# Latent attention: the causal mask of a diagonal score tile is split between a 256-column mask product and the spare rows of the second score product

## The chip, the cores and the metric

The kernel runs on one core of a Trainium2 chip. The metric is the device time in microseconds of one execution. A profiled execution gives the trace; TensorE's matmuls are called PE in it and its weight loads PEld, VectorE is DVE, ScalarE is ACT, GpSimd is POOL, and SPq and ACTq are DMA issues by SyncE and ScalarE.

## The reference

The program is a small two-block network on `x` of shape (4, 1024, 256): windowed attention, a block with latent attention and a mixture of experts, rotary attention, and a second mixture of experts. The change touches latent attention alone. Cut to what matters, per batch b of 4 with t = 1024, H = 16 heads of D = 64:

```python
q = (x @ Wq).reshape(b, t, H, D)                  # 32 columns without, 32 with rotary embedding
ckv = x @ Wkva                                    # 32 latent columns, 32 rotary columns shared by all heads
kv = (kv_latent @ Wkvb).reshape(b, t, H, NOPE)
k = concat([kv, rope(k_rope)]);  v = concat([kv, 0])
att = einsum('bhqd,bhkd->bhqk', q, k) / sqrt(D)
att = where(tril(ones((t, t))), att, -inf)        # causal mask
y = einsum('bhqk,bhkd->bhqd', softmax(att), v)
out = y.reshape(b, t, H * D) @ Wo
```

## The kernel before

The program is five phases one after the other; the latent phase is `latent_attention`, from about 389 to 1543 us of the span. Its work is written out by hand for each engine and ordered by `LatentPlan`; engines meet at semaphores.

The queries are multiplied beforehand by the key projection, so that keys and values are the 32 latent columns and the keys are shared by all heads. A step m (64 of them, 16 per batch) handles four heads and two query tiles of 128, t = 0 and 1, at tile `pos` and `7 - pos` with `pos = m % 16 // 4`. So a step always has 9 units: one for each key tile up to and including the diagonal one, over both query tiles. The last unit of each query tile (unit `pos` and unit 8) is the diagonal one, where the causal mask applies. Two units make a pair s, which shares one buffer `S2[s % 2]` of two PSUM banks: a bank per unit, 512 columns, 4 heads x 128 queries, with the 128 keys on the partitions.

**Scores** (`score(u)`, L1640 to L1660). The f32 accuracy is made of high and low parts in fp32r. A unit is `KK` x `QA`, 128 rows (high keys by high and low queries, L1657), and then `KL` x `QB`, 65 rows (L1659): rows 0 to 63 of `KL` are the low parts of the keys, row 64 is all ones, and row 64 of `QB` is the row maximum of each query, negated. So the second product also subtracts the maximum. In a diagonal unit a bf16 product of the identity with `maskT`, -1e30 where the key lies behind the query, comes first and starts the accumulation (L1655), over all 512 columns, with `maskT` repeated for the four heads.

**Around the scores.** ScalarE takes the exponential of a pair twice, into `Phi` in fp32r (L1486) and in place in f32 (L1490); VectorE subtracts the two into `Plo` (L1252); TensorE multiplies `Phi` and `Plo` with the values, four products of 256 columns per unit (`weigh`, L1670), four units behind (`LAG`). The first score product of pair s waits for the subtraction of pair s - 2, as they share `S2`. ScalarE copies the finished outputs out of PSUM (L1498).

**Row maxima.** For step m + 1 and m + 2, `maximum` (L1633 and L1637) computes the scores a second time with queries on the partitions and high parts only, in chunks of up to 512 columns, also with a bf16 mask product ahead on the diagonal; VectorE reduces each chunk (L1240). The maxima are turned and go through DRAM into row 64 of `QB` (`max_down`, L1476 to L1480, issued by ScalarE).

**Also in the stage**: the query projection for step m + 3 (L1585), GpSimd's rotation of the queries and keys (L1374 to L1383, L1354 to L1357), output normalisation (L1390, L1396), the layer norm of the next batch on VectorE (L1184 to L1214), and every fourth step the output product (L1600).

**The head of the stage.** SyncE issues the loads in this order (L1101 to L1111): norm weights, two query weight tables, rotary weights, `wkva`, `cos`, `sin`, the mask table into `R[:, 1, 0, 0:P]`, output weights and `pairs`, and then swaps, stores and loads of the first queries and keys. VectorE fills constants (L1178 to L1180), the third being row 64 of `KL`, and then waits for the mask table to cast it to `maskT` (L1270), ahead of the first `query_low`. GpSimd waits for `cos` and `sin` and rotates query 0, the keys of batch 0 in halves, and query 1. `R` is otherwise used only from the first normalisation on.

Of the kernel before, what the change touches and what calls it, by code (L numbers as in the profile page):

```python
# [7 lines left out]
F32 = mybir.dt.float32  # L8
BF16 = mybir.dt.bfloat16
F32R = mybir.dt.float32r  # L10
# [4 lines left out]
P = 128  # L15
B, T, C = 4, 1024, 256
TT = T // P
# [939 lines left out]
def latent_attention(nc, sems, X, Ud, ROWSd, ident, identb, causal, eps, W, K, nxt):  # L957
    L = LatentPlan()
    UNITS, LAG = L.UNITS, L.LAG
    with ExitStack() as ctx:  # L960
        def sb(name, shape, dt=F32):
            return ctx.enter_context(nc.sbuf_tensor("l_" + name, shape, dt))

        def signal(name):
            return sems.enter_context(nc.semaphore("l_" + name))
# [9 lines left out]
        maskT = sb("maskT", [P, P], BF16)  # L975
# [1 line left out]
        cb, sbias = nxt.scale, nxt.bias  # L977
        st, mv, std, rstd, minus_half = nxt.local()
        rT = sb("rT", [P, 2, KC, TT, P])
        KK, KL = sb("KK", [P, 2, T], F32R), sb("KL", [65, 2, T], F32R)  # L980
        V = sb("V", [P, 2, TT, 192], F32R)
        QA, QB = sb("QA", [P, 4, 4, 2, P], F32R), sb("QB", [65, 4, 4, 2, P], F32R)
        qs = sb("qs", [P, 2, 2, 2, 2 * P], F32R)
        rp, rps = sb("rp", [P, 2, 2, P]), sb("rps", [P, 2, 2, P])
        Phi, Plo = sb("Phi", [P, 3, 2, 4, P], F32R), sb("Plo", [P, 3, 2, 4, P], F32R)
# [2 lines left out]
        R = sb("R", [P, 2, 2, 2 * P])  # L988
# [19 lines left out]
        consts, prepared, weights = (signal(n) for n in ("consts", "prepared", "weights"))  # L1008
# [9 lines left out]
        filled, freed_a, freed_v = signal("filled"), signal("freed_a"), signal("freed_v")  # L1018
        qact, turned, roped = (signal(n) for n in ("qact", "turned", "roped"))
        inverse, normal, yhigh, ylow = signal("inverse"), signal("normal"), signal("yhigh"), signal("ylow")  # L1020
        wlow = signal("wlow")
        qswap, qstored, mstored, mready = ([signal(f"{n}{i}") for i in range(2)]
                                           for n in ("qswap", "qstored", "mstored", "mready"))
        sstored, sready, rstored, rready = ([signal(f"{n}{i}") for i in range(2)]
# [28 lines left out]
        def _(sp):  # L1053
# [50 lines left out]
            for k in range(KC):  # L1104
                sp.dma_start(wp[:, k, :, 1, :], W["l_wrope"][k]).then_inc(pload, 16)
            sp.dma_start(wkva[:, :, :], W["l_wkva"]).then_inc(pload, 16)
            for dst, src in ((cos, K["l_cos"]), (sin, K["l_sin"])):
                sp.dma_start(dst[:, :, :], src).then_inc(tload, 16)
            sp.dma_start(R[:, 1, 0, 0:P], K["causalT"]).then_inc(mload, 16)
# [12 lines left out]
            for m in range(L.FIRST, L.LAST + 1):  # L1122
                d, c, r = m + 3, m - 1, m - 2
                b, ls = m // 16 + 1, m % 16
# [45 lines left out]
                if m % 16 == 2 and m > 16:  # L1170
                    b = m // 16 - 1
# [5 lines left out]
        def _(v):  # L1177
            v.memset(V[:, :, :, 0:64].bitcast(F32), 1.0).then_inc(consts, 1)  # L1178
            v.memset(V[:, :, :, 128:192].bitcast(F32), 1.0).then_inc(consts, 1)
            v.memset(KL[64:65].bitcast(F32), 1.0).then_inc(consts, 1)  # L1180
            def stats1(b, t):
                if t == 0:
                    v.wait_ge(xload, 16 * b)
                v.bn_stats(st[:, t, :], xb[:, t, :]).then_inc(stat1, 1)  # L1184
# [89 lines left out]
            for m, i in steps:  # L1274
# [15 lines left out]
                if L.is_step(m) and m // 16 + 1 < B:  # L1290
                    b, ls = m // 16 + 1, m % 16
# [24 lines left out]
        def _(g):  # L1316
# [50 lines left out]
            def rope_queries(n):  # L1367
                x, y = rp[:, n % 2], rps[:, n % 2]
                hi = qs[:, n % 2, 0, 1, :].rearrange("p (t q) -> p t q", t=2)
                lo = qs[:, n % 2, 1, 1, :].rearrange("p (t q) -> p t q", t=2)  # L1370
                settle(roped, n + 1)
                g.wait_ge(qswap[n % 2], 32 * (n // 2 + 1))
                g.wait_ge(qact, 2 * n + 1)
                g.tensor_tensor(x, x, two(cos, n), ALU.mult).then_inc(turned, 1)  # L1374
                g.tensor_tensor(y, y, two(sin, n), ALU.mult).then_inc(turned, 1)
                g.wait_ge(turned, 4 * n + 2)
                g.tensor_tensor(x, x, y, ALU.add).then_inc(turned, 1)
                if n >= 2:
                    g.wait_ge(qstored[n % 2], 64 * (n // 2))
                g.wait_ge(turned, 4 * n + 3)  # L1380
                g.tensor_copy(hi, x).then_inc(turned, 1)
                g.wait_ge(turned, 4 * n + 4)
                g.tensor_tensor(lo, x, hi.bitcast(F32), ALU.subtract).then_inc(roped, 1)  # L1383
# [9 lines left out]
            def outputs_low(r):  # L1393
# [2 lines left out]
                g.tensor_tensor(outputs(r, Ylo), normalized(r), outputs(r, Yhi).bitcast(F32), ALU.subtract)\  # L1396
                    .then_inc(ylow, 1)

            g.wait_ge(tload, 32)
            rope_queries(0)  # L1400
            for half in range(2):
# [5 lines left out]
            for m, i in steps:  # L1407
# [6 lines left out]
                if L.is_step(m) and m // 16 + 1 < B:  # L1414
                    b, ls = m // 16 + 1, m % 16
# [15 lines left out]
        def _(a):  # L1431
# [42 lines left out]

            def max_down(n):
                a.wait_ge(mstored[n % 2], 16 * (n // 2 + 1))  # L1476
                if n >= 4:
                    a.wait_ge(scored, UNITS * (n - 3))
                a.dma_start(QB[64:65, n % 4].bitcast(F32),
                            MD[n % 2:n % 2 + 1].rearrange("o (t h) q -> o h t q", t=2)).then_inc(mready[n % 2], 16)  # L1480
# [42 lines left out]
            for m, i in steps:  # L1523
# [19 lines left out]
                if L.is_step(m) and m // 16 + 1 < B:  # L1543
                    b, ls = m // 16 + 1, m % 16
# [4 lines left out]
        def _(pe):  # L1549
# [91 lines left out]
            def score(u):  # L1641
                m, t, k, diagonal = L.unit(u)
                b, s = m // 16, u // 2
                bank = S2[s % 2][:, u % 2 * HALF:(u % 2 + 1) * HALF].rearrange("p (h q) -> p h q", h=4)
                if u % UNITS == 0:
                    pe.wait_ge(mready[m % 2], 16 * (m // 2 + 1))
                    if m % 16 == 0:
                        pe.wait_ge(klo, 2 * b + 2)
                        pe.wait_ge(freed_v, L.after("piece", (b, L.VALUE)))
                if u == 0:  # L1650
                    pe.wait_ge(wlow, 2)
                if u % 2 == 0 and s >= 2:
                    pe.wait_ge(lowered, s - 1)
                if diagonal:
                    pe.matmul(bank, identb[:, :], maskT[:, None, :].broadcast_to([P, 4, P]), start=True,  # L1655
                              stop=False, skip_group_check=True)
                pe.matmul(bank, KK[:, b % 2, k * P:(k + 1) * P], QA[:, m % 4, :, t, :], start=not diagonal,  # L1657
                          stop=False, skip_group_check=diagonal)
                pe.matmul(bank, KL[:, b % 2, k * P:(k + 1) * P], QB[:, m % 4, :, t, :], start=False, stop=True,  # L1659
                          skip_group_check=diagonal).then_inc(scored, 1)  # L1660

            def weigh(u):
# [29 lines left out]
            for n in range(L_PAIRS):  # L1692
                mm = pe.matmul(S2[n // 4][:, n % 4 * C:(n % 4 + 1) * C], pairs[:, n, :], won[:, n, :],
                               start=True, stop=True)
            mm.then_inc(prepared, 1)
            pe.wait_ge(consts, 4)
            for m, i in steps:
                u = m * UNITS + i
                if L.is_step(m):
# [1218 lines left out]
def build(nc, w, k, out, upto=5):  # L2918
    with ExitStack() as ctx:
        def sb(name, shape, dt=F32):  # L2920
# [15 lines left out]
        phases = [  # L2936
            lambda sems: windowed_attention(nc, sems, X, MODT, ROWS, ident, identb, mask, causal, eps, w, k, nxt),
            lambda sems: latent_attention(nc, sems, X, U, ROWS, ident, identb, causal, eps, w, k, nxt),
            lambda sems: experts(nc, sems, "m0", X, U, MODT, ROWS, ident, identb, eps, w, k, None, nxt),
            lambda sems: rope_attention(nc, sems, X, MODT, ROWS, ident, identb, causal, eps, w, k, nxt),  # L2940
# [16 lines left out]
def tables():  # L2957

    f = np.float32
    i = np.arange(P)  # L2960
    k = {"ident": np.eye(P, dtype=f)}
    k["causal"] = np.where(i[None, :] <= i[:, None], 0, MASKED).astype(f)
    q = 32 * np.arange(2)[None, :, None] + i[:, None, None] % 32
    off = i[None, None, :] - q
    k["pen"] = np.where((off >= 0) & (off < WINDOW), 0, MASKED).astype(f)
    k["hot"] = (i[None, None, :] % WINDOW == q).astype(f)
    k["parity"] = (i[:, None] // A_DH % 2 == np.arange(2)[None, :]).astype(f)

    k["causalT"] = np.ascontiguousarray(k["causal"].T)

    t = np.arange(T, dtype=f)

    def angles(theta, d):
        freqs = (1.0 / f(theta) ** (np.arange(0, d, 2, dtype=f) / f(d))).astype(f)
        a = np.repeat(freqs, 2)[:, None] * t[None, :]
        sign = np.where(np.arange(d) % 2 == 0, -1, 1)[:, None]
        return np.cos(a.astype(np.float64)), np.sin(a.astype(np.float64)) * sign

    c, s = angles(100000.0, ROPE)
    k["l_cos"], k["l_sin"] = (np.tile(x, (4, 1)).reshape(P, TT, P).astype(f) for x in (c, s))  # L2980
    c, s = angles(10000.0, C)
    scale = C ** -0.25
    km = lambda a: np.ascontiguousarray((a * scale).astype(f).reshape(KC, P, T).transpose(1, 0, 2))
    k["rcos"], k["rsin"] = km(c), km(s)
    for name, M in (("m0", MOE0), ("m1", MOE1)):
        E = M["experts"]
        e = np.arange(E)
        k[name + "_lower"] = np.broadcast_to((e[None, :] < e[:, None]).astype(f), (P, E, E)).copy()
    return k
# [71 lines left out]
```

## Time and profile before

| | us |
|---|---|
| median of 3 runs | 2640.64 |
| lowest, highest run | 2635.53, 2642.32 |
| profiled execution, its own time | 2641.81 |
| its span | 2640.0 |
| TensorE busy, of the span | 2412.7 |
| VectorE busy | 1796.9 |
| ScalarE busy | 1348.8 |
| GpSimd busy | 927.3 |
| mean granted TensorE clock, of full speed | 0.962 |

The span runs from the first to the last instruction of the trace; a run's time has about 1.8 us more. Times of instructions are microseconds from the span's start. Matmuls are pipelined and their ends are modelled: the start of one and the start of the next tell what one costs, the durations overlap.

### The profile page before, as it was taken

How to read it: one execution, taken by the hardware profiler on the slowest of the kernel's cores; microseconds unless marked ns; L12 is line 12 of the kernel's file. 1: busy time of each engine (PE TensorE's matmuls, PEld its weight loads, DVE VectorE, ACT ScalarE, POOL GpSimd, SP SyncE). 2: the span in 40 equal slices, each digit the busy share in tenths (PEclk: the TensorE clock that was granted, in tenths of full speed). 3: DMA queues.
4: the chain of work that ended last, by engine and by line, in shares of the span. 5: the costliest groups of instructions: out<-in, count | busy, mean ns of one | idle time of the engine just before them, and what ended most of it. 6: DMA issues, size and time to landing. Idle time of an engine off the chain costs nothing. (4 is left out here: it accounts for less than half of the span.)

```text
span 2640.0 us, 45233 instructions
## 1 busy us (share of the span) xinstructions
PE 2412.7 (91%) x16852; PEld 1983.4 (75%) x16852; DVE 1796.9 (68%) x3056; ACT 1348.8 (51%) x2031; POOL 927.3 (35%) x1046
## 2 busy tenths in 40 slices
PE   7999868999999999999999969999768888999998
PEld 5777655777777777777777758888657776888887
DVE  6888864886778767876777646666466657666664
ACT  5666533766666666665666733333234434332322
POOL 1233333464446354645444331212346641001000
PEclk8999988999999999999999979999879998999999
DMA  4011114433343334333433243332301104121221
GB/s 140 27 35 52 30 39 124 123 104 105 98 137 101 104 105 143 96 101 102 134 109 106 62 131 103 102 105 74 110 26 35 35 29 132 44 75 35 81 57 41
DMA packets 193802, 223.80 MB, mean 85 GB/s; under 512 B 37400, under 2 KB 157232, under 8 KB 189936
## 3 DMA queue, kind: packets, MB, share of 16 engines
q1 hardware_dynamic: 191792, 220.38, 28.3%
q8 instruction: 135, 2.21, 0.3%
q10 hardware_dynamic: 1792, 0.53, 0.1%
q14 instruction: 83, 0.68, 0.1%
HBM read 150.95 MB, written 55.73 MB: 78 GB/s over the span
## 5 line engine op out<-in xcount | busy, mean ns | idle before, releaser
L1240 DVE TENSOR_REDUCE l_negmax<-l_mx 128x1 f32<-128x512 f32 (+3 forms) x608 | 394.4, 654 | 131.7 <-PE l_mx L1637 130.5
L1486 ACT ACTIVATE l_Phi<-l_s 128x1024 fp32r<-128x1024 f32 x288 | 295.1, 1025 | 182.5 <-PE l_s L1659 176.0
L1252 DVE TENSOR_TENSOR l_Plo<-l_s,l_Phi 128x1024 fp32r<-128x1024 f32 x288 | 350.1, 1216 | 15.5 <-ACT l_s L1490 15.1
L1670 PE MATMUL l_o<-l_Phi,l_V 128*128 128x256 f32 x1152 | 307.0, 288 | 6.6 <-ACT l_Osb L1498 2.3
L1657 PE MATMUL l_s<-l_QA,l_KK 128*128 128x512 f32 x576 | 280.3, 487 | 27.2 <-DVE l_Plo L1252 23.5
L1670 PE MATMUL l_o<-l_Plo,l_V 128*128 128x256 f32 x1152 | 300.2, 282 | 0.0
L1490 ACT ACTIVATE l_s<-l_s 128x1024 f32<-128x1024 f32 x288 | 295.0, 1024 | 0.0
L2786 ACT ACTIVATE m_hidhi<-m_h 128x512 fp32r<-128x512 f32 x168 | 106.2, 632 | 359.5 <-DVE m_h L2635 359.5
L1637 PE MATMUL l_mx<-l_KK,l_QA 128*128 128x512 f32 (+3 forms) x768 | 271.7, 394 | 6.5 <-DVE l_negmax L1240 2.7
L1670 PEld LDWEIGHTS l_o<-l_Phi,l_V 128*128 128x128 f32 x1152 | 219.6, 191 | 40.4 <-issue 29.1
L1659 PE MATMUL l_s<-l_QB,l_KL 65*128 65x512 f32 x576 | 229.3, 398 | 0.0
L1670 PEld LDWEIGHTS l_o<-l_Plo,l_V 128*128 128x128 f32 x1152 | 219.1, 190 | 13.2
L1390 POOL TENSOR_TENSOR l_Osb<-l_Osb,l_R 64x512 f32<-64x512 f32 x128 | 164.0, 1281 | 138.8 <-DMA l_R<-l_rd 133.3
L2888 PE MATMUL m_a<-m_wdhi,m_hidhi 128*128 128x256 f32 x672 | 194.1, 289 | 1.1 <-DVE m_hidlo L2639 1.1
L2639 DVE TENSOR_TENSOR m_hidlo<-m_h,m_hidhi 128x512 fp32r<-128x512 f32 x168 | 122.5, 729 | 105.7 <-ACT m_hidhi L2786 105.7
L2888 PE MATMUL m_a<-m_wdhi,m_hidlo 128*128 128x256 f32 x672 | 190.1, 283 | 0.0
L2888 PE MATMUL m_a<-m_wdlo,m_hidhi 128*128 128x256 f32 x672 | 189.8, 282 | 0.0
L1374 POOL TENSOR_TENSOR l_rp<-l_rp,next_store 128x256 f32<-128x256 f32 x64 | 47.0, 734 | 341.1 <-DMA l_rps<-l_rp 340.7
L2792 ACT ACTIVATE m_sg<-m_g 128x512 f32<-128x512 f32 x168 | 99.5, 592 | 123.6 <-PE m_g L2875 123.4
L1637 PEld LDWEIGHTS l_mx<-l_KK,l_QA 128*128 128x128 f32 x768 | 141.6, 198 | 24.8 <-issue 6.5
L1657 PEld LDWEIGHTS l_s<-l_QA,l_KK 128*128 128x128 f32 x576 | 110.8, 192 | 58.2 <-DVE l_Plo L1252 42.7
L2635 DVE TENSOR_TENSOR m_h<-m_u,m_sg 128x512 f32<-128x512 f32 x168 | 116.1, 691 | 39.5 <-PE m_u L2875 17.6
(469 smaller groups left out, 6383.9 us busy)
## 6 DMA issues: line engine op xcount, KB each, us to landing
l_qd<-l_qs SPq DMA_DIRECT2D x256, 128.0 KB, 2.4
l_QA<-l_qd SPq DMA_DIRECT2D x64, 512.0 KB, 3.5
l_QB<-l_qd SPq DMA_DIRECT2D x64, 256.0 KB, 4.3
l_R<-l_rd SPq DMA_DIRECT2D x128, 128.0 KB, 2.9
m_spread<-m_combs SPq DMA_DIRECT2D x62, 256.0 KB, 5.1
m_spread<-m_combs SPq DMA_DIRECT2D x124, 128.0 KB, 4.9
xs<-next_store SPq DMA_DIRECT2D x32, 256.0 KB, 2.0
l_rps<-l_rp SPq DMA_DIRECT2D x128, 64.0 KB, 1.9
```

The lines of the kernel that those rows point to most:

```text
L1240: v.tensor_reduce(negmax[:, n % 2, at + h0:at + h1], piece_of(number, chunk), AX.X, ALU.max, negate=True).then_inc(reduced, 1)
L1252: v.tensor_tensor(Plo[:, s % 3].rearrange("p u h q -> p (u h q)"), S2[s % 2][:, :], Phi[:, s % 3].rearrange("p u h q -> p (u h q)").bitcas ...
L1390: g.tensor_tensor(Osb[rows, r % 3, :, 0:2 * P], Osb[rows, r % 3, :, odd * 2 * P:(odd + 1) * 2 * P], R[rows, r % 2], ALU.mult).then_inc(nor ...
L1486: a.activation(Phi[:, s % 3].rearrange("p u h q -> p (u h q)"), S2[s % 2][:, :], ACT.Exp, scale=L_D ** -0.5).then_inc(exped, 1)
L1490: a.activation(S2[s % 2][:, :], S2[s % 2][:, :], ACT.Exp, scale=L_D ** -0.5).then_inc(exped, 1)
L1637: mm = pe.matmul(bank[:, h - h0, :], QA[:, n % 4, h, t, :], KK[:, b % 2, k0 * P:k1 * P], start=not diagonal, stop=(h == h1 - 1), skip_grou ...
L1657: pe.matmul(bank, KK[:, b % 2, k * P:(k + 1) * P], QA[:, m % 4, :, t, :], start=not diagonal, stop=False, skip_group_check=diagonal)
L1659: pe.matmul(bank, KL[:, b % 2, k * P:(k + 1) * P], QB[:, m % 4, :, t, :], start=False, stop=True, skip_group_check=diagonal).then_inc(scor ...
L1670: mm = pe.matmul(O[:, odd * 2 * P:(odd + 1) * 2 * P].rearrange("p (j q) -> p j q", j=2), V[:, b % 2, k, 64 - 64 * odd:192 - 64 * odd], src ...
L2635: v.tensor_tensor(h[:, n % 2, :], Ub[n % 2][:, :], sg[:, n % 2, :], ALU.mult).then_inc(mul, 1)
L2639: v.tensor_tensor(hidlo[:, n % 3, :], h[:, n % 2, :], hidhi[:, n % 3, :].bitcast(F32), ALU.subtract).then_inc(low, 1)
L2888: mm = pe.matmul(acc[q // 2][:, (q % 2) * C:(q % 2 + 1) * C], x[:, n % 3, q * P:(q + 1) * P], w[:, j, :], start=(j == 0 and q % 2 == 0 and ...
```

## The change

In diagonal units the mask product covers only queries 0 to 63 of each tile: 4 blocks of 64 columns instead of 4 of 128. For queries 64 to 126 the mask comes out of the second score product, which in diagonal units uses 128 rows instead of 65. Rows 65 to 127 of `KL` hold rows 64 to 126 of the causal table (-1e30 where the key lies behind that query), repeated for each key tile; rows 65 to 127 of `QB` hold a shifted identity, with a one in column 64 of row 65, column 65 of row 66, and so on, repeated for each head and query tile. Query 127 masks nothing. In other units the product uses rows 0 to 64 as before.

The table `l_edge` (64 x 2 x 128 floats) is loaded into spare space in `R` after `wkva` and ahead of `cos`. GpSimd copies it into `KL[64:128]` (2048 elements per partition; row 64 becomes the ones, and VectorE's memset of that row is gone) and into `QB[64:128]` for all four buffers (4096 elements per partition), before it rotates query 0. ScalarE's first load into row 64 of `QB` and TensorE's unit 0 wait for both copies.

```diff
-        KK, KL = sb("KK", [P, 2, T], F32R), sb("KL", [65, 2, T], F32R)
+        KK, KL = sb("KK", [P, 2, T], F32R), sb("KL", [P, 2, T], F32R)
-        QA, QB = sb("QA", [P, 4, 4, 2, P], F32R), sb("QB", [65, 4, 4, 2, P], F32R)
+        QA, QB = sb("QA", [P, 4, 4, 2, P], F32R), sb("QB", [P, 4, 4, 2, P], F32R)
...
-        wlow = signal("wlow")
+        wlow, eload, edged = signal("wlow"), signal("eload"), signal("edged")
...
             sp.dma_start(wkva[:, :, :], W["l_wkva"]).then_inc(pload, 16)
+            sp.dma_start(R[64:P, 0, :, 0:P], K["l_edge"]).then_inc(eload, 16)
             for dst, src in ((cos, K["l_cos"]), (sin, K["l_sin"])):
...
-            v.memset(KL[64:65].bitcast(F32), 1.0).then_inc(consts, 1)
...
+            g.wait_ge(eload, 16)
+            g.tensor_copy(KL[64:P].rearrange("p b (t k) -> p (b t) k", k=P),
+                          R[64:P, 0, 0, None, 0:P].broadcast_to([64, 2 * TT, P])).then_inc(edged, 1)
+            g.tensor_copy(QB[64:P].rearrange("p d h t q -> p (d h t) q"),
+                          R[64:P, 0, 1, None, 0:P].broadcast_to([64, 32, P])).then_inc(edged, 1)
+            g.wait_ge(edged, 2)
             g.wait_ge(tload, 32)
             rope_queries(0)
...
                 a.wait_ge(mstored[n % 2], 16 * (n // 2 + 1))
+                if n == 0:
+                    a.wait_ge(edged, 2)
...
                 if u == 0:
                     pe.wait_ge(wlow, 2)
+                    pe.wait_ge(edged, 2)
                 if u % 2 == 0 and s >= 2:
                     pe.wait_ge(lowered, s - 1)
+                rows = slice(0, P if diagonal else 65)
                 if diagonal:
-                    pe.matmul(bank, identb[:, :], maskT[:, None, :].broadcast_to([P, 4, P]), start=True,
+                    pe.matmul(bank[:, :, 0:64], identb[:, :], maskT[:, None, 0:64].broadcast_to([P, 4, 64]), start=True,
                               stop=False, skip_group_check=True)
                 pe.matmul(bank, KK[:, b % 2, k * P:(k + 1) * P], QA[:, m % 4, :, t, :], start=not diagonal,
                           stop=False, skip_group_check=diagonal)
-                pe.matmul(bank, KL[:, b % 2, k * P:(k + 1) * P], QB[:, m % 4, :, t, :], start=False, stop=True,
+                pe.matmul(bank, KL[rows, b % 2, k * P:(k + 1) * P], QB[rows, m % 4, :, t, :], start=False, stop=True,
                           skip_group_check=diagonal).then_inc(scored, 1)
...
-            pe.wait_ge(consts, 4)
+            pe.wait_ge(consts, 3)
...
+    k["l_edge"] = np.ones((P // 2, 2, P), f)
+    k["l_edge"][1:, 0], k["l_edge"][:, 1] = k["causal"][P // 2:P - 1], np.eye(P, k=-1)[P // 2:]
```

## Rows read from the trace of the kernel before

**Rows 1.** The head of the profile's page.
```profile
span 2640.0 us, 45233 instructions
```

**Rows 2.** Windows: stretch, its length, busy us of each engine (instructions), granted clock, DMA.
```profile
438.00:1525.00 1087.00, 1041.54 (x6116) 828.02 (x6116) 795.81 (x1277) 725.57 (x977) 519.12 (x579) 0.99 0.36 108
```

**Rows 3.** Tile `l_s`: ns min/median/max, first and last start; then idle before it, times.
```profile
L1657 PE MATMUL l_s<-l_QA,l_KK x576: 389/497/988, 438.2 to 1520.3; 128*128 128x512 f32 x192
...
L1659 PE MATMUL l_s<-l_QB,l_KL x576: 389/398/628, 439.0 to 1520.7; 65*128 65x512 f32 x192
...
L1252 DVE TENSOR_TENSOR l_Plo<-l_s,l_Phi x288: 1206/1215/1226, 444.8 to 1523.1; 128x1024 fp32r<-128x1024 f32 x144
...
  DVE l_Plo L1252: 79.9, 183
```

**Rows 4.** Windows of two neighbouring stretches, columns as above.
```profile
800.40:818.40 18.00, 17.04 (x100) 12.97 (x98) 17.93 (x30) 13.55 (x20) 12.66 (x16) 1.00 0.35 103
818.40:830.40 12.00, 12.00 (x87) 10.98 (x88) 6.64 (x11) 6.09 (x8) 10.93 (x15) 1.00 0.48 135
```

**Rows 5.** Timeline: first and latest mask product on the path walked back.
```profile
438.16 0.65 PE L1655 MATMUL l_s<-l_maskT,identb 128*128 128x512 bf16 x1
...
1520.23 0.39 PE L1655 MATMUL l_s<-l_maskT,identb 128*128 128x512 bf16 x1
```

**Rows 6.** Timeline, TensorE: scores without and with a mask product (start, duration in us).
```profile
801.20 0.40 PE L1657 MATMUL l_s<-l_QA,l_KK 128*128 128x512 f32 x1
801.44 0.40 PE L1659 MATMUL l_s<-l_QB,l_KL 65*128 65x512 f32 x1
...
808.37 0.39 PE L1655 MATMUL l_s<-l_maskT,identb 128*128 128x512 bf16 x1
...
808.82 0.39 PE L1659 MATMUL l_s<-l_QB,l_KL 65*128 65x512 f32 x1
```

**Rows 7.** Timeline, TensorE: masks of the maxima, and value products of 256 columns.
```profile
800.00 0.28 PE L1633 MATMUL l_mx<-causal,identb 128*128 128x256 bf16 x1
800.04 0.48 PE L1637 MATMUL l_mx<-l_KK,l_QA 128*128 128x256 f32 x2
800.37 0.28 PE L1633 MATMUL l_mx<-causal,identb 128*128 128x256 bf16 x1
...
802.02 0.28 PE L1670 MATMUL l_o<-l_Plo,l_V 128*128 128x256 f32 x1
802.14 0.28 PE L1670 MATMUL l_o<-l_Phi,l_V 128*128 128x256 f32 x1
```

**Rows 8.** Timeline of the stage's head.
```profile
391.91 1.76 DVE L1180 MEMSET l_KL<- 1x2048 f32 x1 [0.48 <-issue]
...
393.35 0.42 SPq L1108 DMA_DIRECT2D next_store<-in_l_cos  x1
...
403.87 0.23 DVE L1270 CAST l_maskT<-l_R 128x128 bf16<-128x128 f32 x1 [10.19 <-DMA l_R<-in_causalT]
...
406.66 0.73 POOL L1374 TENSOR_TENSOR l_rp<-l_rp,next_store 128x256 f32<-128x256 f32 x1 [20.38 <-DMA l_rps<-l_rp]
...
421.48 1.19 PE L1637 MATMUL l_mx<-l_KK,l_QA 128*128 128x512 f32 x2 [1.73 <-DMA l_KK<-l_KK]
```

**Rows 9.** DMA issues of the head (KB each, us to landing); windows of 2 us.
```profile
next_store<-in_l_cos SPq DMA_DIRECT2D x1, 512.0 KB, 5.4
...
l_wkva<-in_l_wkva SPq DMA_DIRECT2D x1, 64.0 KB, 3.8
...
398.00:400.00 2.00, 1.97 (x9) 1.51 (x10) 0.00 (x0) 0.00 (x0) 0.00 (x0) 1.00 1.07 305
```

**Rows 10.** GpSimd's groups by line and form: busy us, mean ns.
```profile
L1396 POOL TENSOR_TENSOR l_Ylo<-l_Osb,l_Yhi 128x512 fp32r<-128x512 f32 x64 | 82.4, 1287 | 89.2 <-ACT l_Yhi L1504 88.3
...
L1374 POOL TENSOR_TENSOR l_rp<-l_rp,next_store 128x256 f32<-128x256 f32 x64 | 47.0, 734 | 341.1 <-DMA l_rps<-l_rp 340.7
...
L1381 POOL CAST l_qs<-l_rp 128x256 fp32r<-128x256 f32 x64 | 25.5, 398 | 8.4
```

## The prediction

> **What bounds the kernel now.** I read the page first, for its span [rows 1]: 2640.0 us of an execution of 2641.81, so 1.8 us lie outside the span. It stands 1.2 us above the median of the runs, 2640.64. I make the sum against it and carry the difference over to the median.
>
> Then the windows [rows 2]. The change touches one stage, latent attention, from 389 us on. Its head is loads and projections; from 438 to 1525 us come 64 steps of 9 score units. There TensorE is busy 1041.5 of 1087 us at 0.99 of its clock, VectorE 796, ScalarE 726. The windows make TensorE look like the only bound. The tile view of `l_s` says otherwise [rows 3]: the engine about to touch the score bank stood idle 79.9 us, 183 times, until a subtraction at L1252 was over. Nearly all of that is TensorE waiting to refill a bank. There are 288 pairs of units, so in up to 64% of them TensorE waits for VectorE, 0.44 us each. Modelled ends hide part of such waits in "busy". The loop is scores, two exponentials (L1486, L1490), subtraction (L1252), scores two pairs later.
>
> Two neighbouring windows show both kinds of stretch [rows 4]. From 800.4 to 818.4 us VectorE is busy 17.93 of 18.00 us: here the row maxima, the subtractions and the layer norm of the next batch set the pace. From 818.4 to 830.4 us TensorE is busy all 12.00 us and VectorE 6.64.
>
> To count, I stepped back through the timeline from the stage's last subtraction (starts 1523.10), going each time to whichever was later, the instruction before on the same engine or the one that released it, and reckoning a matmul over when the next could start. Of the 1085 us passed, about 565 lie on TensorE, 350 on VectorE, 88 on ScalarE, 40 on GpSimd. This path holds 81 of the 128 mask products, the first at 438.16, the latest at 1520.23 [rows 5]; by how large a gap I call a wait, it is 77 to 88. The mask at 808.37 is one that it passes by.
>
> **The mask product.** Each of the 64 steps has two diagonal units, and each has a bf16 mask product of 512 columns. With it, mask start to KL start takes 808.82 - 808.37 = 0.45 us; without it KK start to KL start takes 801.44 - 801.20 = 0.24 us [rows 6]. So the mask costs 0.21 to 0.22 us, its 512 columns at 2.4 GHz.
>
> For 256 columns the nearest row is the mask of the maxima at L1633, bf16 ahead of f32 as well. With two 256-column products behind it, it repeats after 0.37 us; such a product alone takes 0.12 (802.02 to 802.14), so this mask costs 0.13 [rows 7]. All of it is little more than 256 columns at 2.4 GHz, so the f32 weight load behind a mask of this width is still covered. I take 0.12, a saving of 0.10 us per diagonal unit. The bounds: 0.08, with 0.13 against 0.21, and 0.11, half of today's cost.
>
> **What else changes on TensorE.** The KL product has 128 rows instead of 65 in diagonal units. KK's pass has 128 rows and KL's 65, and both have the same shortest duration, 389 ns [rows 3]; rows don't cost time. I cost it at nothing. The wait on `edged` before unit 0 is at 438 us, 25 us behind even the slowest copies below; the one at ScalarE's first load of a row of maxima lies after the first maxima, which start at 421 us [rows 8].
>
> **How much reaches the end.** If every mask were on the path: 128 x 0.10 = 12.8 us. By the path I walked: 81 x 0.10 = 8.1 us, and a path that I shorten can only be overtaken by another, so this is nearer a ceiling. From below: where TensorE waits for VectorE anyway a shorter mask may just lengthen the wait; 105 of 288 pairs have no such wait, 0.36 x 12.8 = 4.7 us. A waiting pair isn't lost for sure, since VectorE's row maxima themselves wait for TensorE and move forward with it. I take the middle, 6.4 us. What is late next is L1252 behind the row maxima.
>
> **The head.** Added: one load of 64 KB, two GpSimd copies (64 x 2048 and 64 x 4096) and four waits. Removed: VectorE's memset of one row, 1.76 us. VectorE next waits until 403.87 for the mask table, so removing it gives nothing.
>
> The load sits ahead of cos, sin, the mask table and the output weights, all of which shift by one issue (0.42 us for cos [rows 8]). cos takes 5.4 us from issue to landing, because the DMA engines are full: from 398 to 400 us their share is 1.07 at 305 GB/s [rows 9]. So the issue is hidden behind the queue, and the 64 KB cost what they take at 305 GB/s, 0.2 us. GpSimd starts on a swap that queues behind those loads, and VectorE's first cast on the table, so I charge 0.2 us.
>
> The copies: the load is issued at about 393.3. The one before it (also 64 KB) took 3.8 us to land and the one after it 5.4, so 397.1 to 398.8 [rows 8, 9]. GpSimd's cast of 256 elements per partition takes 398 ns, 1.55 ns an element: 6144 elements make 9.5 us. Its two-input operation takes 734 ns for 256 and 1287 for 512, 2.16 ns an element and 0.18 fixed; with that fixed part the cast is 0.85 ns an element and the two copies take 5.6 us. At the two-input rate they take 13.6 [rows 10]. GpSimd is idle for 20.4 us up to 406.66, when the swap lands, and then works through rope, keys and rope in this order; the first maxima at 421.48 wait for the doubled keys [rows 8]. With 5.6 to 9.5 us the copies end between 402.7 and 408.3; I take 405, hidden. Without that cover they delay everything one for one: 1.6 us at the slow end of the cast, and 398.8 + 13.6 = 412.4, 5.7 us late, at the two-input rate.
>
> **Sum.** -6.4 + 0.2 = -6.2 us: 2641.8 becomes 2635.6 for a profiled execution, 2640.6 becomes 2634.4 for the median.
>
> **Rivals.**
> - *All of it arrives.* TensorE really is the bound and VectorE follows it everywhere. For it: 1041.5 of 1087 us busy in the steps. Against it: the 183 waits and the full VectorE window. -12.6 us, 2628.0.
> - *Next to nothing arrives.* Either the VectorE loop takes nearly all of it (below 3 us), or the copies run at the two-input rate and give 5.7 of 6.4 back. For it: masks in windows like 800.4 to 818.4; the copy has a broadcast input that no row shows. 2638 to 2641, centre 2640.
> - *Slower: the mask's output in pieces.* The product now writes four runs of 64 floats with gaps. L1633 writes two runs of 128 with gaps at no visible price, and no row has runs of 64. If the pass took twice today's 512-column one, 0.43 us, each diagonal unit would lose 0.21: 17 us over the 81 on the path, 27 over all, 2657 to 2667. It decides once the 256-column pass costs 0.32 us: 81 x 0.10 = 8 us.
>
> The Trainium skill (PSUM — Partial Sum Buffer, Specifications) has a rule for this last one: an output pattern that isn't contiguous slows matmuls significantly. By that rule alone the forecast would end on the slow side; the L1633 rows speak against it for runs of 128, and by the 8-byte lines that the page names, 64 floats would be whole lines too.
>
> **Chances and range.** What a measurement of this kernel can tell from no change is 0.3%, 7.9 us: faster means below 2632.7, slower above 2648.6. Forecast (a gain of 3.5 to 9.5 us) 0.48, of which 0.08 beyond 7.9; all arrives 0.20; next to nothing 0.22; slower by the pattern 0.07; the rest 0.03, split 0.02 same and 0.01 slower. Faster 0.28, same 0.64, slower 0.08. The forecast's own range is 2631 to 2637. The 8-in-10 range reaches down over all-arrives to 2627.5 and up to 2641.5, over next-to-nothing; outside are the slow case (0.08), some 0.06 of all-arrives and some 0.04 of next-to-nothing.
>
> **What the profile of the changed kernel would show.** Mask start to KL start 0.35 us in an undisturbed diagonal unit; KL's load and pass as before with 128 rows; two GpSimd copies between 397 and 408 us and rope at 406.7 to 407; stage steps ending 6 us earlier in all; more idle before L1657 until L1252 than 79.9 us if the gain is swallowed. Wrong would be: a mask pass of 0.3 us or more, copies over 10 us, or the stage shorter by under 3 or over 10 us.

## The result, and the profile after

| | before | after |
|---|---|---|
| median, us | 2641.48 (6 runs) | 2628.57 (6 runs) |
| lowest, highest | 2635.53, 2644.17 | 2624.28, 2632.34 |
| profiled execution, its span | 2641.81, 2640.0 | 2632.34, 2630.3 |

The ratio is 0.9957, with a 95% interval from 0.9946 to 0.9968: 11.4 us faster (8.5 to 14.3). The forecast was 2634.4 within 2627.5 to 2641.5, a gain of 6.2 us, and "within 0.3%" as the likeliest of the three. The time lies in the range, but below the forecast's own 2631 to 2637 and next to the 2628.0 of "all of it arrives"; the kernel is faster by 0.43%, which had been given 0.28. Two more measurements of the same kernel (below) give 9.5 and 8.7 us, so 9.9 us on average of the three.

The windows of the 64 steps, from the first to the last second score product (columns as in [rows 2]; there the window is wider, the same cut of before is 1081.7 us long):

```profile
435.70:1513.10 1077.40, 1029.08 (x6097) 816.86 (x6095) 793.37 (x1274) 721.91 (x974) 514.92 (x576) 0.99 0.37 109
```

The stretch is 4.3 us shorter, although it has 13 us less to do on TensorE. The tile view of `l_s` after (L1665, L1667 and L1669 are L1655, L1657 and L1659 of before, [rows 3]):

```profile
L1667 PE MATMUL l_s<-l_QA,l_KK x576: 389/476/776, 435.1 to 1512.8; 128*128 128x512 f32 x192
...
L1669 PE MATMUL l_s<-l_QB,l_KL x576: 389/397/628, 435.7 to 1513.1; 65*128 65x512 f32 x160, 128*128 128x512 f32 x32
...
L1665 PE MATMUL l_s<-l_maskT,identb x128: 269/283/437, 435.0 to 1512.7; 128*128 128x256 bf16 x128
...
  DVE l_Plo L1252: 83.7, 182
  DMA l_QB<-l_md: 15.1, 29
```

The second product's shortest and median time, 389 and 397 ns, stay what they were (389 and 398), though 128 of the 576 products now have 128 rows. The waits for the subtraction are up from 79.9 us, and the waits for the row of maxima (`l_QB<-l_md`) are up from 9.0 us, 17 times, in the same view of before.

A diagonal unit in the timeline after, TensorE alone (start, duration in us):

```profile
800.44 0.28 PE L1665 MATMUL l_s<-l_maskT,identb 128*128 128x256 bf16 x1
800.48 0.47 PE L1667 MATMUL l_s<-l_QA,l_KK 128*128 128x512 f32 x1
800.79 0.40 PE L1669 MATMUL l_s<-l_QB,l_KL 128*128 128x512 f32 x1
```

Mask start to KL start is 0.35 us against 0.45 in [rows 6]: 0.10 us less. Over all 128 diagonal units the median goes from 0.457 to 0.352 us; KK start to KL start in the undisturbed units without a mask is 0.230. The mask product cost 0.227 us and costs 0.122 now, so 13.4 us come off TensorE.

The head after, GpSimd alone, for [rows 8] and [rows 10]:

```profile
395.25 1.89 POOL L1400 CAST l_KL<-l_R 64x2048 fp32r<-64x2048 f32 x1 [10.53 <-DMA l_R<-in_l_edge]
397.09 3.60 POOL L1402 CAST l_QB<-l_R 64x4096 fp32r<-64x4096 f32 x1
403.85 0.72 POOL L1374 TENSOR_TENSOR l_rp<-l_rp,next_store 128x256 f32<-128x256 f32 x1 [3.16 <-DMA l_rps<-l_rp]
```

The copies take 5.5 us and are over 3.2 us before the swap lands; they are hidden. This trace's stage begins 1.6 us earlier than in the trace of before, in a phase that the change doesn't touch, and its head, up to the first second score product, is 1.8 us shorter (48.1 against 49.8 us). In the later traces the head takes 49.3 us in the kernel before, 47.9 and 48.3 in the changed one, 47.9 and 49.5 in the half mask alone, and 50.5 in the changed kernel with the full mask. So one kernel's heads can differ by 1.6 us, and whether the change shortens the head isn't settled.

### The profile page after: what moved, and what is told of

It reads as the page before. It is cut to its first block and busy times, and to the rows that moved or that the text cites. A ratio compares the mean times of both kernels' runs of the same rounds, so it can differ in the third digit from the quotient of the medians.

```text
span 2630.3 us, 45237 instructions
## 1 busy us (share of the span) xinstructions
PE 2401.4 (91%) x16852; PEld 1973.8 (75%) x16852; DVE 1795.5 (68%) x3055; ACT 1347.4 (51%) x2031; POOL 931.5 (35%) x1048
## 3 DMA queue, kind: packets, MB, share of 16 engines
q1 hardware_dynamic: 191936, 220.45, 28.8%
## 5 line engine op out<-in xcount | busy, mean ns | idle before, releaser
L1667 PE MATMUL l_s<-l_QA,l_KK 128*128 128x512 f32 x576 | 267.5, 464 | 30.2 <-DVE l_Plo L1252 24.9
L1669 PE MATMUL l_s<-l_QB,l_KL 65*128 65x512 f32 (+1 forms) x576 | 230.8, 401 | 0.0
L1667 PEld LDWEIGHTS l_s<-l_QA,l_KK 128*128 128x128 f32 x576 | 111.3, 193 | 62.1 <-DVE l_Plo L1252 44.7
```

Of the source, the lines that this page charges most:

```text
L1669: pe.matmul(bank, KL[rows, b % 2, k * P:(k + 1) * P], QB[rows, m % 4, :, t, :], start=False, stop=True, skip_group_check=diagonal).then_in ...
```

## The experiments

All were timed beside the kernel before on the same chip; times are differences from it, worked out from the ratio. The kernel before had a median of 2640.83 us beside e1 to e4, 2637.01 beside e5 to e8 and 2637.64 beside e9 to e12, so medians of different jobs aren't subtracted. "Stretch" is the time from the first to the last second score product in the one trace of each run.

| run | change of time, us | interval | stretch, us |
|---|---|---|---|
| before; again (e5) | +1.1 | -1.6 to +3.7 | 1081.7; 1079.4 |
| changed kernel; again (e4, e11) | -11.4; -9.5; -8.7 | -14.3 to -8.5; -12.4 to -6.3; -11.9 to -5.8 | 1077.4; 1072.0; 1073.1 |
| half mask alone (e1, e12) | -6.1; -8.4 | -8.7 to -3.7; -11.3 to -5.5 | 1080.4; 1072.1 |
| all but the half mask (e2) | -1.6 | -4.0 to +0.5 | 1078.4 |
| no score mask (e3) | -12.4 | -15.8 to -9.0 | 1067.5 |
| mask and half of it again (e8) | +8.4 | +5.5 to +11.3 | 1091.8 |
| light maxima (e6); with half mask (e7) | -26.9; -33.0 | -30.9 to -22.7; -37.7 to -28.5 | 1056.2; 1050.4 |
| light maxima and exponentials (e9); with half mask (e10) | -55.7; -60.9 | -58.8 to -52.2; -64.4 to -57.2 | 1026.8; 1019.6 |

**The half mask alone.**

```diff
-pe.matmul(bank, identb[:, :], maskT[:, None, :].broadcast_to([P, 4, P]), start=True,
+pe.matmul(bank[:, :, 0:64], identb[:, :], maskT[:, None, 0:64].broadcast_to([P, 4, 64]), start=True,
```

> The kernel before with the score mask product over queries 0 to 63 alone (256 columns) and nothing else of the change: no edge rows, no load, no copies, no new waits. It leaves out the mask of queries 64 to 127 in the diagonal score tiles. Theory A (only part of the saving of 0.104 us per mask reaches the end, 0.6 of it, and the head costs 0.2 us): 8 us faster than before. Theory B (all of it reaches the end): 128 x 0.104 = 13.3 us faster. Theory C (the mask gives about 4 us, as the score stretch of the two profiles shows, and the rest of the gain comes from the new head): 4 us faster.

2635.24 us, 6.1 us faster. In its trace mask start to KL start has a median of 0.357 us, 0.100 less than before, so 12.8 us come off TensorE and about half of them arrive. Theory B is out; A's 8 us and C's 4 us both lie inside the interval.

**All of the change but the half mask**: the changed kernel with the line above turned back.

> The changed kernel with its mask product back at 512 columns: load, copies, waits and the 128-row second product stay; the mask of queries 64 to 126 is added twice. Theories A and B: 0 to 1 us slower than before. Theory C: 5 to 7 us faster than before, from a head that starts sooner.

2638.16 us, 1.6 us faster with an interval that holds no change. Theory C is out. Whether the rest of the change gives a microsecond isn't settled; it costs 0.5 us at the most.

**No score mask at all.**

```diff
-                if diagonal:
-                    pe.matmul(bank, identb[:, :], maskT[:, None, :].broadcast_to([P, 4, P]), start=True,
-                              stop=False, skip_group_check=True)
-                pe.matmul(bank, KK[...], QA[...], start=not diagonal,
+                pe.matmul(bank, KK[...], QA[...], start=True,
```

> The kernel before without any mask product in the score tiles (it leaves the causal mask of the scores out; the maxima keep theirs). 0.22 us less per diagonal unit, 128 units, 29 us of TensorE. Theory A: 15 to 19 us faster. Theory B: 28 us faster. Theory C: 9 us faster.

2627.18 us, 12.4 us faster, where TensorE has up to 29 us less to do: 0.43 of it arrives. B's 28 us are out; A's 15 to 19 are missed, though the interval reaches 15.8. The second half of the mask gives about as much again as the first, some 5 us, so a similar share of either is lost.

The 29 us are an upper figure. From the first product of a diagonal unit to its KL product, all 128 units add up to 59.4 us in before, 45.8 in the changed kernel and 37.2 without a mask: 13.6 and 22.2 us less. In the 22 diagonal units that open a pair and had just waited for their bank, KK start to KL start is 0.34 us instead of 0.23, so the shorter of the two masks cost next to nothing there. The end of its tile view of `l_s` (idle time before its instructions: us, times):

```profile
  DVE l_Plo L1252: 93.0, 201
  DMA l_QB<-l_md: 18.6, 29
```

**The changed kernel again, and the kernel before again.**

> The changed kernel once more, for a second profile and another interval. All theories: 11 us faster than before within 3 us. What tells them apart is the length of the stretch from the first to the last second score product in this second trace, 1077.4 us in the first one against 1081.7 of before: B expects 1069, A 1073 to 1075, C 1077 again.

2630.88 us, 9.5 us faster. The stretch of this trace is 1072.0 us against 1077.4 in the first one of the same kernel. It lies between the figures of A and B, and as two traces of one kernel differ by more than the theories do, it doesn't decide.

> The kernel before against itself: ratio 1 within its interval, and a second trace of it. Every theory expects the same time. Its score stretch (first to last second score product) tells how far the 1081.7 us of the first trace was ordinary: if VectorE and ScalarE absorb a good half of the saving (theory A), undisturbed steps repeat within 0.1 us of the first trace and the stretch moves only by a few steps that differ by 1 to 2 us each.

2638.49 us, no difference. The step lengths of these traces are the sharper instrument. A step is taken from its first second score product to that of the next, in us:

```
step   before  before  e2      after   after   after   half    no      mask
               (e5)            (first) (e4)    (e11)   (e12)   mask    + half
34     20.15   20.19   20.16   19.96   19.95   19.96   19.98   19.71   20.38
37     15.14   15.16   15.14   15.05   15.05   15.04   15.24   15.03   15.48
33     15.39   15.53   16.09   15.70   15.44   15.93   15.42   15.62   15.58
28     19.87   21.43   19.89   21.58   19.75   21.22   20.94   21.67   20.07
```

Steps like 34 repeat within 0.05 us and give the saving of their two diagonal units in full: 0.20 us with the half mask, 0.44 without any. Steps like 37 give 0.09, and without any mask 0.11: one half mask's worth, and nothing more however much is taken off (one trace of the half mask alone shows nothing at all, 15.24). Steps like 33 vary by 0.7 us and give nothing that can be seen in one trace. Steps 12, 28 and 44, where the next batch's keys and values are made, vary by 2 us in every kernel alike, and step 13 behind them by 1 us. The window of step 28 in two traces of the changed kernel, the first one and e4:

```profile
907.84:929.42 21.58, 21.23 (x120) 16.73 (x118) 11.42 (x18) 13.41 (x20) 12.53 (x13) 0.91 0.38 111
```

```profile
907.73:927.49 19.76, 19.39 (x120) 15.29 (x118) 10.89 (x17) 13.40 (x20) 11.30 (x12) 1.00 0.40 120
```

The granted clock is 0.91 in the one and 1.00 in the other: for part of the step TensorE ran at 1.2 GHz instead of 2.4. Three such steps and the ones behind them, each slow or not in a given execution, are the 5 us between these two stretches, and most of the 8 us between the two of the half mask alone.

So I add up the 57 other steps of the 63 that can be measured (without 12, 13, 28, 29, 44 and 45). Beside them stands the time in which TensorE's products, in the same steps, waited for two loads into `QB` from DRAM, the queries and the row of maxima (all in us, one figure per trace):

| | 57 steps | waits for the loads |
|---|---|---|
| before | 960.2; 961.1 | 5.6; 4.1 |
| all but the half mask (e2) | 961.3 | 6.4 |
| changed kernel | 955.7; 955.6; 955.6 | 7.5; 8.4; 8.0 |
| half mask alone | 957.1; 955.8 | 10.5; 8.6 |
| no score mask | 950.2 | 9.0 |
| mask and half of it again | 970.8 | 3.4 |
| light maxima; with half mask | 936.4; 932.4 | 6.1; 7.5 |
| light maxima and exponentials; with half mask | 913.4; 909.0 | 5.7; 10.4 |

The changed kernel's three traces agree within 0.1 us: 5.1 us less than the 960.7 of before, where 57 steps of two masks have 12.0 us less to do. That is 0.42 of it; without any mask it is 10.5 of up to 25.9 us, 0.41. The waits for the two loads grow by 3.1 us, nearly half of the 6.9 us that don't arrive. Steps 19, 35 and 51 show it one by one: their lengths vary from 15.0 to 16.2 us, and without the wait for the row of maxima they are 14.77 to 14.82 us in all nine traces of the kernel before, the changed one, all but the half mask, the half mask alone and no mask. There the row of maxima sets the length, and a shorter mask gives nothing.

These steps account for 5.1 of the 9.9 us by which the whole runs are faster on average. The rest lies in the head, the six steps and the other phases, which differ between executions by as much; no run ties it to the change. A lower clock isn't what takes the saving away: over all runs a mean granted clock higher by 0.001 goes with 1.4 us less time, and in e1, e3, e4, e11 and e12 the mean clock differs from that of the kernel before by 0.0008 at the most, some 1 us.

**More mask instead of less.**

```diff
                     pe.matmul(bank, identb[:, :], maskT[:, None, :].broadcast_to([P, 4, P]), start=True, ...)
+                    pe.matmul(bank[:, :, 0:64], identb[:, :], maskT[:, None, 0:64].broadcast_to([P, 4, 64]), start=False, ...)
```

> The kernel before with a second mask product of 256 columns, strided as in the change, behind the first in each diagonal unit (the mask of queries 0 to 63 is added twice). 128 times about 0.11 us more on TensorE, 13.6 us. Theory A: 5 to 8 us slower, as much as half the mask gains. If all of TensorE's time counts in this direction: 14 us slower. In its trace the two mask products tell whether a strided 256-column pass costs more than its columns.

2644.78 us, 8.4 us slower, just above A's 5 to 8; all of TensorE's time, 14 us, is outside the interval. The stretch grows by 10 to 12 us, the 57 steps by 10.1 of 13.0 us. The waits stay as they were (in the tile view of `l_s` the waits for the subtraction are 79.2 us, those for the row of maxima 9.2). So by the steps 0.78 of added work arrives, against 0.42 of work taken away; the whole runs, with their intervals, can't tell the two shares apart. Its timeline (start, duration in us) also prices the strided pass by itself:

```profile
792.01 0.39 PE L1655 MATMUL l_s<-l_maskT,identb 128*128 128x512 bf16 x1 [0.29 <-DVE l_Plo L1252]
792.24 0.27 PE L1657 MATMUL l_s<-l_maskT,identb 128*128 128x256 bf16 x1
792.27 0.48 PE L1659 MATMUL l_s<-l_QA,l_KK 128*128 128x512 f32 x1
792.59 0.40 PE L1661 MATMUL l_s<-l_QB,l_KL 65*128 65x512 f32 x1
```

Mask start to KL start is 0.58 us here; the median over all 128 is 0.571, 0.114 more than with one mask. Four runs of 64 floats with gaps cost little more than their 256 columns at 2.4 GHz (0.107 us).

**What absorbs it: VectorE?** The row maxima are made light, then the half mask is added to that.

```diff
-v.tensor_reduce(negmax[:, n % 2, at + h0:at + h1], piece_of(number, chunk), AX.X, ALU.max,
+v.tensor_reduce(negmax[:, n % 2, at + h0:at + h1], piece_of(number, chunk)[:, :, 0:32], AX.X, ALU.max,
```

> The kernel before with every row maximum taken over the first 32 keys of its chunk instead of all (it leaves most of the maxima out, so the exponentials are wrong). It takes about 0.5 us off each of 608 VectorE reductions. Base for the next run. If VectorE's turn in the loop is what absorbs (A), this alone makes the kernel 40 to 90 us faster, the wait of TensorE on the subtraction falls well below 79.9 us; if TensorE is the only bound, it changes under 5 us.

> The previous kernel with the score mask product over 256 columns instead of 512 (it also leaves out the mask of queries 64 to 127). Against the previous one: if VectorE absorbed the missing part (A), the full 13.3 us now arrive, at least 11; if something else absorbs it (ScalarE's exponentials or the exchange between two score buffers), again 5 to 7 us.

2610.08 and 2602.86 us. Taking some 0.5 us off each reduction gives 26.9 us, under the 40 to 90 expected, and the half mask on top gives 7.2 us by the medians, 6.1 by the ratios, 5.8 in the stretch, 4.0 in the 57 steps. The wait for the subtraction falls from 79.9 to 23.4 us, as expected. So VectorE does hold TensorE up, but with its queue relieved the half mask gives no more than before. My theory A failed in this. The idle times in the tile view of `l_s`, light maxima first, then with the half mask:

```profile
  ACT l_s L1490: 63.8, 88
  DVE l_Plo L1252: 23.4, 55
  DMA l_QB<-l_md: 14.0, 28
```

```profile
  ACT l_s L1490: 65.9, 92
  DVE l_Plo L1252: 27.7, 60
  DMA l_QB<-l_md: 16.1, 34
```

VectorE's wait for the second exponential, 15.1 us in before, is now 63.8: the time over ScalarE and VectorE back to the bank remains.

**Or that path as a whole?** Both exponentials over the first unit of a pair alone, on top of the light maxima:

```diff
-a.activation(Phi[:, s % 3].rearrange("p u h q -> p (u h q)"), S2[s % 2][:, :], ACT.Exp,
+a.activation(Phi[:, s % 3, 0].rearrange("p h q -> p (h q)"), S2[s % 2][:, 0:HALF], ACT.Exp,
...
-a.activation(S2[s % 2][:, :], S2[s % 2][:, :], ACT.Exp, ...)
+a.activation(S2[s % 2][:, 0:HALF], S2[s % 2][:, 0:HALF], ACT.Exp, ...)
```

> The kernel with row maxima over 32 keys per chunk, and both exponentials over the first unit of each pair alone (512 instead of 1024 elements; it leaves the exponentials of every second unit out, with a constant in their place, and most of the maxima). The path from the scores over ScalarE and VectorE back to the score bank is 0.9 us shorter than with light maxima alone. Base for the next run. If TensorE becomes the bound nearly everywhere, it is 20 to 60 us faster than the light maxima (2610.1 us); if that path was not what held TensorE, under 5 us.

> The previous kernel with the score mask product over 256 columns (it leaves the mask of queries 64 to 127 out). If the missing half of the saving is taken by the time from the scores over ScalarE and VectorE back to the bank, it now arrives: 12 to 14 us faster than the previous kernel. If it is lost elsewhere on TensorE, 5 to 8 us again.

2582.85 and 2576.83 us. The first is 28.8 us faster than the light maxima by the ratios, in the 20 to 60 expected, but the half mask gives 6.0 us by the medians and 5.3 by the ratios, 7.3 in the stretch and 4.4 in the 57 steps. So with that path shortened the missing part doesn't arrive either. Now 41 of the 63 steps are shorter by 0.15 us or more (26 from before to after), also those of the kind that had given half:

```
step         34      37      39      35      33
e9           20.00   14.28   14.29   14.37   14.39
e10          19.80   14.08   14.08   14.79   15.76
```

And yet steps 33 and 35 are 1.37 and 0.42 us longer. What the loads of `QB` hold up is in the waits of the stretch from 438 to 1500 us (total us, times, longest), e9 first, then e10 (L1657 and L1639 are L1655 and L1637 of before):

```profile
PEld l_mx L1639 <- DMA l_QB<-l_qd: 6.7, 8, 2.2
...
PE l_mx L1639 <- DMA l_QB<-l_qd: 3.5, 3, 1.8
PEld l_s L1657 <- DMA l_QB<-l_md: 2.8, 5, 0.9
...
PE l_s L1657 <- DMA l_QB<-l_md: 1.6, 3, 0.7
```

```profile
PEld l_mx L1639 <- DMA l_QB<-l_qd: 10.3, 10, 2.9
...
PE l_mx L1639 <- DMA l_QB<-l_qd: 5.4, 6, 2.5
...
PEld l_s L1657 <- DMA l_QB<-l_md: 5.1, 6, 1.6
PE l_s L1657 <- DMA l_QB<-l_md: 3.9, 6, 1.4
```

The two loads of `QB` from DRAM, the queries of the step after next and the row of maxima of the next step, hold these products (PE rows) 3.5 + 1.6 = 5.1 us in the one and 5.4 + 3.9 = 9.3 in the other (KK's product adds 0.5 and 1.1). That is 4.2 us more, out of the 6 to 8 us that don't arrive here. Step 33 of e10 holds one wait of 1.4 us for the row of maxima and e9's none, which is its 1.37 us. So the loads, which the forecast never looked at, are a second absorber. It is one trace of each kernel, and steps like 33 vary by 0.7 us in equal kernels, so the size is rough. No run takes the loads' waits away, so it isn't shown that the saving would then arrive.

**Is there something beyond the half mask?**

> The changed kernel a third time, beside the half mask alone on the same chip. If the edge rows, the load and the copies give something of their own (11.4 and 9.5 us were gained in all, 6.1 by the half mask alone, 1.6 by the rest alone), it is 3 to 5 us faster than the half mask alone again; if that was spread between executions, the two lie within 2.5 us, both 6 to 10 us faster than before.

> The half mask alone (it leaves the mask of queries 64 to 127 out) a second time. 6 to 8 us faster than before if the first measurement holds; 9 to 11 if it was low by spread.

2627.37 us for the changed kernel and 2629.42 for the half mask alone: 8.7 and 8.4 us faster than before, no difference between the two. So the 5 us between them in the first comparisons come from neither kernel's work, as far as these repeats tell. Their undisturbed steps are alike as well (step 34: 19.96 and 19.98), so the 128-row product costs nothing that can be seen.

## Why the prediction was right, and where it wasn't

**The mask product.** 0.10 us per diagonal unit and 128 of them; measured 0.105, 13.4 us. The row of L1633 [rows 7] gave the price of a 256-column mask, 0.12 to 0.13, to a hundredth. The sharpest rival, a price for output in runs of 64 floats, is settled by the run with both masks: 0.114 us. The rule of the Trainium skill (PSUM — Partial Sum Buffer, Specifications) that output which isn't contiguous slows matmuls significantly doesn't hold for such runs in these traces.

**The share that reaches the end.** I took 6.4 us of 12.8. The half mask alone measured 6.1 and 8.4, the whole change 9.9 on average and 5.1 in the 57 steps. So about half is right for what the shorter mask gives, while the whole runs gained more than the forecast, by an amount that no run explains. And "all of it arrives", whose 2628.0 lies nearest the first median, doesn't describe what happens: taking the whole mask away would then give 29 us, not 12.4. The path walked back, with 81 masks or 8.1 us as a ceiling, stands above the 5.1 us of the steps and the 7.2 us of the half mask alone on average, and below the 9.9 of the whole change.

The working behind the lower end was wrong in one reading. I took the 183 waits of [rows 3] for pairs of units. They count a stalled weight load and the stalled product behind it as two; the same view of before says who waited (us, times):

```profile
  PEld l_s L1657: 42.7, 87
  PE l_s L1657: 23.5, 61
  DVE l_Plo L1252: 15.1, 16
  PEld l_s L1655: 9.0, 20
  PE l_s L1655: 4.7, 15
```

At most 107 of 288 pairs waited. With 181 pairs free of a wait the lower end would have been 0.63 x 12.8 = 8.0 us, not 4.7, and the forecast would have been 8 us: nearer to the 9.9 measured on average, but further from the steps, whose 0.42 of 12.8 us is 5.4. So 6.4 came out near the steps partly by luck. The premise behind the lower end, that a pair without a wait gives its saving in full, doesn't hold: steps 19, 35 and 51 gave nothing.

And I named only VectorE as what is late next. It is one of several. From before to after the weight loads of `l_mx` wait longer for a bank that VectorE reduces, those of `l_s` for the subtraction and for the row of maxima. The waits of TensorE's weight loads over the whole span (total us, times, longest), before:

```profile
PEld l_mx L1633 <- DVE l_negmax L1240: 46.5, 160, 1.5
...
PEld l_s L1657 <- DVE l_Plo L1252: 42.7, 87, 1.1
...
PEld l_s L1657 <- DMA l_QB<-l_md: 3.4, 6, 1.1
```

After:

```profile
PEld l_mx L1641 <- DVE l_negmax L1240: 51.0, 176, 1.5
PEld l_s L1667 <- DVE l_Plo L1252: 44.7, 89, 1.3
...
PEld l_s L1667 <- DMA l_QB<-l_md: 5.7, 12, 1.0
```

The other traces repeat it: 46.2 to 46.5, 42.7 to 44.2 and 3.4 to 3.8 us in the three with the full mask (before, e5, e2), 51.0 to 51.4, 44.7 to 45.5 and 5.7 to 6.8 in the three of the changed kernel. A weight load stalls longer than the product behind it (42.7 us of loads against 23.5 of products in the view above), so these 4.5, 2.0 and 2.3 us are not all lost; they say where the time went, not exactly how much. In the 57 steps the two loads hold the products for 3.1 us more, of 6.9 that are missing; how the rest divides between VectorE and ScalarE wasn't settled.

**The head.** The copies took 5.5 us, just under the 5.6 to 9.5: the fit with a fixed part was the right one, 0.84 ns an element and 0.18 us fixed from the two rows. They were hidden as forecast. The 0.2 us charged for the 64 KB can't be told from the -1.6 us (-4.0 to +0.5) of all but the half mask.

**The chances.** I gave "within 0.3%" 0.64 for a forecast of 6.2 us with the border at 7.9. The half mask alone lies on either side of that border, the changed kernel a little beyond. That the first measurement gave 11.4 and the others 9.5 and 8.7 has no cause in the score steps, whose sum is the same in all three traces; the intervals overlap.

## What to carry to other kernels

An engine that is 96% busy in a stage can still pass on only half of what it is relieved of: count the work of the edit on a path walked back, and take less than that. Beside the engines that alternate with it, list every transfer whose start hangs on that engine and whose length doesn't; here it was the row of maxima and the queries, which held TensorE 3 us more with the change, and 4 us more with the other engines relieved. Compare step lengths between traces before comparing spans: steps that repeat within 0.05 us show 0.1 us, where whole runs spread over 8 us.

## What the runs showed of the hardware

- A bf16 product of 256 columns into PSUM in four runs of 64 floats, 512 bytes apart, costs 0.114 to 0.122 us ahead of an f32 product, as one in runs of 128 does.
- A second product of 128 rows costs what one of 65 rows does: shortest and median time 389 and 397 ns after, 389 and 398 before, and a step like 34 takes 19.96 us with 128 rows and 19.98 with 65.
- GpSimd's cast from f32 to fp32r with a repeated input of 128 elements: 1.89 us for 2048 and 3.60 us for 4096 elements a partition, 0.84 ns an element.
- In one step of 20 us TensorE's granted clock was 0.91 in one execution and 1.00 in another of the same kernel, and the step took 21.58 and 19.76 us. Three steps of 64 are like that.
- Without a mask ahead, a score unit's second product starts 0.23 us after its first, but 0.34 us in a unit that opens a pair and had to wait for its bank (median of 77 such units in the kernel before).
